# A 48-row layout for half 1's row maxima, a reduce in the top-k, and dummy matmul pairs in layer 1

### What is the reference?

```python
# layer 0, cross-attention
scores = jnp.einsum('bqhd,bkhd->bhqk', q, k) / jnp.sqrt(jnp.float32(D)).astype(h.dtype)
top_s, top_i = jax.lax.top_k(scores, TOPK)            # TOPK = 16 of 77
attn = jax.nn.softmax(top_s, axis=-1)
vg = jnp.take_along_axis(v_bh[:, :, None, :, :], top_i[..., None], axis=3)
# layer 1, self-attention over 2N tokens
s = jnp.einsum('bqhd,bkhd->bhqk', q, k) * scale
s = jnp.where(mask, s, jnp.finfo(s.dtype).min)
a = jax.nn.softmax(s, axis=-1)
return jnp.einsum('bhqk,bkhd->bqhd', a, v)
# layers 2 and 3: the same without the mask
```

### What does the change do?

The order list: the cost of `xturn` in layer 0 no longer names VectorE for odd steps (ScalarE did that copy before as well), the cost of half 1's `wturn` names ScalarE for both copies, and the kernel now does half 1's second copy there. The scheduler gives no gap-filling warm step ahead of layer 1's half 0 maxima; in their place two dummy matmuls stand behind every odd unit of the first 16. Half 1's maxima go into one 48-row layout of 8 heads in place of two of 24 rows with 4 heads: 2 transposes instead of 4, a copy of 48x256 instead of 24x512, 2 DMAs instead of 4. Of the two DMAs of half 0's first set, the second is issued by ScalarE. In layer 1 the negation of the maxima is folded into the split, one instruction less. In the top-k the negated maximum is made by a `tensor_reduce` instead of a `tensor_scalar`.

```diff
--- before.py
+++ after.py
@@ -142,13 +142,13 @@
         c = [(AC, 0.6)]
     if name == "top" and step[-1] % 2:
         c = [(DV, 1.8)]
-    if name == "xturn" and step[-1] % 2:
+    if name == "xturn" and step[-1] % 2 and step[1]:
         c = [c[0], (DV, 0.7)]
     if name == "up":
         c = [(PE, 1.9 if step[1] == 0 else 1.1), c[1]] if step[-1] % 2 == 0 else [c[1]]
         if step[1] == 0:
             c = c + [(DV, 0.48)]
-    if name == "wturn" and step[-1] == 0:
+    if name == "wturn" and (step[-1] == 0 or step[1]):
         c = [c[0], (AC, 0.6)]
     if name == "project" and step[1] == 1:
         c = [(PE, 2.0), (DV, 2.1)]
@@ -503,11 +503,13 @@
         elif ("mask", 8) in seen or ("modulate", 3) in seen and ("mask", 3) not in seen:
             bank = 4
         gap = start - pe_free
-        if engine == PE and bank is not None and step[0] != "max_turn":
+        if engine == PE and bank is not None and step[0] != "max_turn" and step[:3] != ("maxima", 1, 0):
             n = min(MOST, int(gap * (TAIL_FILL if ("attend", 3, 0, 15) in seen else FILL) / WARM_COST))
             if n > 0:
                 s.append(("warm", bank, n, int(("mask", 8) in seen)))
         s.append(step)
+        if step[:3] == ("maxima", 1, 0) and step[3] < 16 and step[3] % 2:
+            s.append(("warm", 0, 2, 1))
         if step == ("project", 0, 0):
             s.append(("warm", 7, 5, 0))
         if step == ("ctx_keys", 0):
@@ -591,11 +593,11 @@
         QS = [sb(f"q_stacked_{g}", [P, J, LG], BF16) for g in range(G)]
         KS = [sb(f"k_stacked_{s}", [P, J, L], BF16) for s in range(2)]
         VA = [sb(f"values_{s}", [P, T, H * 32]) for s in range(2)]
-        mneg = [sb(f"minus_max_{g}", [P, 2 * TG, 2, 4]) for g in range(G)]
+        mneg = [sb("minus_max_0", [P, 2 * TG, 2, 4]), sb("minus_max_1", [P, TG, 2, 8])]
         mnegk = sb("minus_max_first_keys", [P, 2 * TG, 2, 4])
         biased = sb("biased_scores", [P, 2, L], BF16)
-        m3 = [sb(f"max_parts_{g}", [P, 2 * TG, 2, 3, 4], BF16) for g in range(G)]
-        mT = [sb(f"max_rows_{g}", [24, 2, LG], BF16) for g in range(G)]
+        m3 = [sb("max_parts_0", [P, 2 * TG, 2, 3, 4], BF16), sb("max_parts_1", [P, TG, 2, 3, 8], BF16)]
+        mT = [sb("max_rows_0", [24, 2, LG], BF16), sb("max_rows_1", [ROWS, LG], BF16)]
         xmax = [sb(f"cross_max_{g}", [P, TG, H]) for g in range(G)]
         EX = [sb(f"cross_probs_{g}", [P, TG, H * NC]) for g in range(G)]
         room = [sb(f"room_{g}", [P, 4096]) for g in range(G)]
@@ -677,7 +679,7 @@
 
         shared = """first_in consts_in front_w rest_w ada_gates_in ada_in late_w mask_in base silu select_made mod_ps gate_ps mod_in gates_in gate3_in bias_base bias_made prep_dve
             any_made ctx_st ctx_T ctx_LT ctx_k_ps ctx_k_in ctx_bq ctx_row_ps ctx_row_made ctx_row_in ctx_blocks
-            ctx_m_ps ctx_m_in ctx_v_ps ctx_v_in gated mask_made mask_ps mask_in_place a_ready a_used a_minus a_joined
+            ctx_m_ps ctx_m_in ctx_v_ps ctx_v_in gated mask_made mask_ps mask_in_place a_ready a_used a_joined
             b_ready b_exp b_pv stored""".split()
         halves = """x_in ln rs xn xb xnT h f_ps f_rope f_qk f_part f_stack st_act st_dve fv_ps v_in m_part m_ps m_T m_in
             u uT rec on onT oT y_ps x xs_ps x_max x_sub x_e xT p_act p_dve xv up_ps up2_ps gate_out hid w_ps w_max w_sub
@@ -731,13 +733,21 @@
 
             return 2 * PAIRS[j // 2] + j % 2
 
-        def max_at(t, j):
-
-            return TG * (j // 4) + t, j % 4
+        def max_at(g, t, j):
+
+            return (t, j) if g else (TG * (j // 4) + t, j % 4)
 
         def set_range(hs):
 
-            return slice(0, 2 * TG) if hs is None else slice(TG * hs, TG * hs + TG)
+            return slice(0, TG) if hs is None else slice(TG * hs, TG * hs + TG)
+
+        def rows_in(queue, g, hs, i):
+
+            if hs is None:
+                return queue.dma_start(QS[g][64 * i + ROWS:64 * i + ROWS_MAX, :, :],
+                                       mT[g][24 * i:24 * i + 24, :]).then_inc(S["m_in", g], 16)
+            return queue.dma_start(QS[g][64 * i + ROWS:64 * i + ROWS_MAX, 4 * hs:4 * hs + 4, :],
+                                   mT[g][12 * i:12 * i + 12, hs, :]).then_inc(S["m_in", g], 16)
 
         def unit_bank(l, g, u):
 
@@ -789,10 +799,8 @@
                     sp.wait_ge(S["m_T", g], 2 * (l - 1) + hs + 1)
                     if hs:
                         sp.wait_ge(S["m_in", g], 64 * (l - 1) + 32)
-                for h in (range(2) if hs is None else (hs,)):
-                    for i in range(2):
-                        sp.dma_start(QS[g][64 * i + ROWS:64 * i + ROWS_MAX, 4 * h:4 * h + 4, :],
-                                     mT[g][12 * i:12 * i + 12, h, :]).then_inc(S["m_in", g], 16)
+                for i in range(1 if hs == 0 else 2):
+                    rows_in(sp, g, hs, i)
 
             def ctx_row(l):
 
@@ -1030,7 +1038,10 @@
                 a_.activation(WP[g][:, t, :], WP[g][:, t, :], ACT.Exp).then_inc(S["w_e", g], 1)
 
             def wturn(g, t, k):
-                if k == 0:
+                if k and g:
+                    act.wait_ge(S["wT", g], 2 * t + 2)
+                    out_of(WPT[g][:, t, 4:8, :].rearrange("p a n -> p (a n)"), PS[:, BANK_W, :], S["wt_dve", g])
+                elif k == 0:
                     act.wait_ge(S["wT", g], 2 * t + 1)
                     out_of(WPT[g][:, t, 0:4, :].rearrange("p a n -> p (a n)"), PS[:, chain(0, g)[2], :], S["wt_act", g])
 
@@ -1099,9 +1110,12 @@
                 act.wait_ge(S["m_ps", g], l if hs is None else 2 * (l - 1) + hs + 1)
                 src = PS[:, BANK_M[g], :].bitcast(BF16)
                 if hs is None:
-                    out_of(mT[g][:, :, :], src[0:24, 0:2 * LG].rearrange("p (h n) -> p h n", h=2), S["m_T", g])
+                    out_of(mT[g][:, :], src[0:ROWS, 0:LG], S["m_T", g])
                 else:
                     out_of(mT[g][:, hs, :], src[0:24, LG * hs:LG * hs + LG], S["m_T", g])
+                if hs == 0:
+                    act.wait_ge(S["m_T", g], 2 * (l - 1) + 1)
+                    rows_in(act, g, hs, 1)
 
             def scores(l, g, grp):
                 n = unit_b(l, g) // 2 + grp
@@ -1494,7 +1508,7 @@
 
                 dst = PS[:, BANK_M[g], :].bitcast(BF16)
                 for n in range(2 * TG)[set_range(hs)]:
-                    ins = t_.transpose(dst[0:24, P * n:P * n + P],
+                    ins = t_.transpose(dst[0:ROWS if hs is None else 24, P * n:P * n + P],
                                        m3[g][:, n, :, :, :].rearrange("p i r j -> p (i r j)"), identb[:, :])
                 ins.then_inc(S["m_ps", g], 1)
 
@@ -1506,7 +1520,7 @@
                 if grp == 8 and g == 0:
                     pe.wait_ge(S["m_in", g], 64 * l)
                 if u == 0:
-                    pe.wait_ge(S["m_in", g], 64 * l if g else 64 * l - 32)
+                    pe.wait_ge(S["m_in", g], 32 * l if g else 64 * l - 32)
                     if g == 0:
                         front_done(pe, l, 1)
                         pe.wait_ge(S["mask_in_place"], 4)
@@ -1780,7 +1794,7 @@
                     S["w_sub", g], 1)
 
             def wturn(g, t, k):
-                if k:
+                if k and g == 0:
                     dve.wait_ge(S["wT", g], 2 * t + 2)
                     v.tensor_copy(WPT[g][:, t, 4:8, :].rearrange("p a n -> p (a n)"),
                                   PS[:, BANK_W, :]).then_inc(S["wt_dve", g], 1)
@@ -1851,7 +1865,8 @@
                         dve.wait_ge(S["t_e", g], u - 1)
                     elif g:
                         dve.wait_ge(S["t_e", 0], u + 3)
-                    v.tensor_scalar(nm8[:, sl, :], v8[:, 0, :, 0], -1.0, None, ALU.mult).then_inc(S["t_negm", g], 1)
+                    v.tensor_reduce(nm8[:, sl, :], v8[:, 0, :, 0:1], AX.X, ALU.max, negate=True).then_inc(
+                        S["t_negm", g], 1)
                     for h in range(8):
                         v.match_replace(W1[:, h, :], v8[:, 0, h, :], scores_[:, h, :], TAKEN).then_inc(s_, 1)
                 if k == 2:
@@ -1895,19 +1910,19 @@
                 dve.wait_ge(S["a_ready"], n + 1)
                 if l == 1:
                     t, i, j = head_of(u)
-                    row, c = max_at(t, j)
+                    row, c = max_at(g, t, j)
                     if n >= 2:
                         dve.wait_ge(S["a_used"], n - 1)
                     v.tensor_tensor_reduce(biased[:, n % 2, :], scores_, MB[:, TG * g + t, :], 1.0, TAKEN, ALU.add,
                                            ALU.max, mneg[g][:, row, i, c:c + 1]).then_inc(S["a_used"], 1)
                 elif kh is None:
                     t, i, j = head_of(u)
-                    row, c = max_at(t, j)
+                    row, c = max_at(g, t, j)
                     v.tensor_reduce(mneg[g][:, row, i, c:c + 1], scores_, AX.X, ALU.max, negate=True).then_inc(
                         S["a_used"], 1)
                 else:
```

(14 more changed lines are left out.)

### What does the profiler show before the change?

One profiled execution on the slowest core, in us unless ns is written; L12 is line 12 of the kernel. 1 busy time (PEld: TensorE's weight loads), 2 busy tenths in 40 slices (PEclk: granted clock), 3 DMA queues, 4 the chain that ended last, 5 costly groups with the idle time before them and its releaser, 6 DMA issues.

```text
span 544.2 us, 9231 instructions; the slowest of 8 cores (538.2 to 544.2 us)
## 1 busy us (share of the span) xinstructions
PE 457.3 (84%) x3445; PEld 226.5 (42%) x3445; DVE 328.4 (60%) x1132; ACT 257.1 (47%) x551; POOL 69.5 (13%) x89
## 2 busy tenths in 40 slices
PE   8878687759878998989998778896999987789896
PEld 4454553446643222233454534222235555332354
DVE  4656967995677738702675578594027735880372
ACT  3535453743323242466545335535674434448443
POOL 3241244430100000000001210001011011100101
PEclk9999677858988566999999997779599999778998
DMA  8820000000020000000000020000000000000000
GB/s 232 209 97 2 1 1 2 1 1 1 2 96 2 2 1 1 3 3 1 2 0 1 1 97 1 3 0 4 0 2 1 1 1 0 2 1 2 2 1 11
DMA packets 3824, 10.75 MB, mean 20 GB/s; under 512 B 1159, under 2 KB 2244, under 8 KB 3268
## 3 DMA queue, kind: packets, MB, share of 16 engines
q1 hardware_dynamic: 3636, 9.90, 6.1%
q10 hardware_dynamic: 144, 0.26, 0.2%
HBM read 9.87 MB, written 0.13 MB: 18 GB/s over the span
## 4 chain that ended last, share of the span: by engine, by line
PE 46%; DVE 21%; issue 5%; ACT 5%; SPq 1%; POOL 1%; DMA 1%; ACTq 0%; DVEq 0%; POOLq 0%
PE PS L1147 40%; PE PS L1407 3%; DVE minus_max L1906 3%; ACT room L1112 2%; DVE minus_max L1911 2%; DVE minus_max_first_keys L1911 1%; DVE stats L1709 1%; DVE k_stacked L1759 1%; PE PS L1246 1%; PE PS L1360 1%; DVE x_state L1807 1%; DVE hidden L1719 1%; SPq L794 1%; POOL rstd L863 1%; DVE out_rows L1747 1%
## 5 line engine op out<-in xcount | busy, mean ns | idle before, releaser
L1112 ACT ACTIVATE room<-PS 128x512 f32<-128x512 f32 x160 | 86.8, 595 | 74.0 <-PE PS L1147 71.6
L1147 PE MATMUL PS<-k_stacked,q_stacked 64*64 64x64 bf16 (+2 forms) x352 | 64.9, 325 | 14.5 <-DVE minus_max_first_keys L1911 3.5
L1147 PE MATMUL PS<-room,values 128*32 128x256 f32 (+1 forms) x896 | 63.9, 382 | 5.6 <-issue 3.3
L1901 DVE CUSTOM_DVE_ANT_0 biased_scores<-PS,self_bias 128x512 bf16<-128x512 f32 x64 | 40.5, 687 | 15.7 <-PE PS L1147 15.5
L863 POOL TENSOR_TENSOR rstd<-ve,minus_half 128x2 f32<-128x2 f32 (+1 forms) x24 | 16.7, 698 | 254.5 <-DVE ve L1714 254.5
L1147 PE MATMUL PS<-ones_bf 128*128 128x512 bf16 x138 | 43.6, 424 | 5.2 <-DVE vectors L1600 3.0
L1147 PE MATMUL PS<-ctx_products,h_channels 128*128 128x308 f32 x112 | 44.0, 476 | 1.3 <-ACT h_channels L922 1.2
L1147 PE MATMUL PS<-q_stacked,k_stacked 64*128 64x256 bf16 x320 | 37.8, 315 | 8.6 <-ACT room L1112 5.1
L1147 PE MATMUL PS<-hidden,select 64*128 64x256 bf16 x384 | 35.8, 299 | 7.5 <-DVE k_stacked L1759 3.5
L1147 PEld LDWEIGHTS PS<-k_stacked,q_stacked 64*128 64x128 bf16 (+1 forms) x352 | 18.3, 108 | 56.6 <-DVE minus_max L1901 19.5
L922 ACT ACTIVATE room<-PS 77x512 f32<-77x512 f32 (+1 forms) x40 | 23.3, 590 | 29.6 <-PE PS L1407 16.9
(11 more groups left out here) (173 smaller groups left out, 768.5 us busy)
## 6 DMA issues: line engine op xcount, KB each, us to landing
weights<-in_weights SPq DMA_DIRECT2D x3, 1280.0 KB, 6.4
weights<-in_weights SPq DMA_DIRECT2D x1, 1088.0 KB
cross_probs<-in_ada_cols SPq DMA_DIRECT2D x1, 896.0 KB, 15.8
room<-in_ada_gates SPq DMA_DIRECT2D x1, 704.0 KB, 10.5
room_layer<-in_gate_rows SPq DMA_DIRECT2D x1, 704.0 KB, 13.7
out_bias<-in_bias_rows SPq DMA_DIRECT2D x1, 640.0 KB, 17.6
rope<-in_rope SPq DMA_DIRECT2D x1, 512.0 KB, 20.7
q_stacked<-max_rows SPq DMA_DIRECT2D x20, 6.0 KB
```

The source lines that it names most:

```text
L1112: a_.activation(GP[:, n % 3, i, :], PS[:, BANK_B[g][(2 * grp + i) % 3], :], ACT.Exp).then_inc(S["b_exp"], 1)
L1147: return t_.matmul(o, a, m, start=start, stop=stop, **kw)
L1901: v.tensor_tensor_reduce(biased[:, n % 2, :], scores_, MB[:, TG * g + t, :], 1.0, TAKEN, ALU.add, ALU.max, mneg[g][:, row, i, c:c + 1]).th ...
```

### How long did it take before?

| what | value |
|---|---|
| median of 3 runs | 546.73 us |
| the profiled execution's own time | 546.12 us |
| its span on the slowest core (core 1) | 544.2 us |
| spans of the 8 cores | 538.2 to 544.2 us |
| mean granted TensorE clock, by core | 0.868 to 0.889 |
| PE / DVE / ACT / POOL busy | 457.3 / 328.4 / 257.1 / 69.5 us |
| share of the chain that ended last: PE / DVE / ACT | 46% / 21% / 5% |

### What was expected?

VectorE in layer 1's first maxima and the top-k, TensorE in the first attends and DMA waits were taken as limits; 3 + 2.4 + 3.4 + 1 = about 9.8 us, 9 kept for overlap: 546.7 to 537.7, predicted 538 us, range 530 to 545.

### What happened to the run time?

Run time went down by 1.0%.

The kernel after takes 540.45 us (median of 4 runs, 539.2 to 543.84) against 546.34 us for the kernel before on the same chip. The ratio is 0.9899, with a 95% interval of 0.9852 to 0.9946. That is 5.9 us less, where 8.7 us less was forecast.

What follows compares the result with a forecast made beforehand.

Steps and rivals of the forecast that it cites:

- the forecast's 3 us for the clock: Layer 1's first maxima and attends: 16 dummies keep TensorE's granted clock from falling to 0.50; counted at 3 us.
- the 4.4 us for the DMA and its issue: Two terms: half 1's maxima with fewer DMAs and shorter split and copy, 3.4 us; ScalarE's issue, 1 us.
- the new order, counted as zero: Reshuffled order and two copies moved to ScalarE: zero gain; named as a risk on half 1's path.
- Top-k, forecast 2.4 us: Top-k on VectorE: 128x8 tensor_scalar waits for GpSimd's multiply; freed, about 0.17 us instead of up to 1.48; 2.4 us saved.
- The DMA of half 1's maxima, forecast 3.4 us with the shorter split: Layers 1 and 2: two fewer issues on SyncE save about 1.5 us each; shorter split and copy some 0.4 us.
- 1 us for ScalarE's issue: Half 0's second DMA of maxima, issued by ScalarE: 0.7 us or less per layer, 1 us in sum.
- that gap: Layer 1, 180.2 to 184.9 us: no dummy stands there, so the clock can fall after all.

### Why the direction was right and the gain a third smaller than forecast

The forecast was 538 us with a range of 530 to 545, and 540.45 us was measured: 5.9 us less where 8.7 us less was forecast. The main cause of the gain is two of the four parts of the change. With the reduce in the top-k alone the kernel took 0.995 of the time before (0.9906 to 0.9994, 2.7 us less), and with the 48-row layout of half 1's maxima alone 0.9948 (0.9915 to 0.9981, 2.8 us less). Together that is 5.5 of the measured 5.9 us, though the intervals (0.3 to 5.1 us and 1.0 to 4.6 us) leave it open how the gain is divided between them. The other two parts, dummies and order, brought nothing in the kernel as it was changed. The range held although the forecast's 3 us for the clock came to nothing, the 4.4 us for the DMA and its issue to 2.8, and the new order, counted as zero, cost time beside the rest.

- **Top-k, forecast 2.4 us: right in mechanism, and the size agrees.** The 128x8 `tensor_scalar` had taken up to 1.48 us and ended with GpSimd's multiply. The `tensor_reduce` takes 0.15 to 0.17 us in all eight places, even when it starts during such a multiply. With it alone the top-k ended 2.5 us earlier (mean over the cores), and the lead was kept to the first masked maximum (2.8 us). The price of the whole kernel, 2.7 us, is known only to 0.3 to 5.1 us.
- **The DMA of half 1's maxima, forecast 3.4 us with the shorter split, and 1 us for ScalarE's issue: mis-sized.** All of it together measured 2.8 us. In layer 2 TensorE's wait fell by 1.2 us (3.9 to 2.7), not 1.5, since the larger DMA takes 0.3 us longer to land; in layer 1 only 1.1 us of wait had been there to lose. The issue on ScalarE brought nothing in layer 1: from the split's start to the first exponential it took 6.34 us before and 6.10 with the layout alone (means), and 0.2 of these 0.24 us are the folded instruction. There the issue on ScalarE's queue took 1.39 us on core 1, about as long as the two in a row on SyncE's (0.84 and 0.72 us). In layers 2 and 3 it took 0.75 to 0.76 us, and the way from the copy of the maxima to the next exponential became 0.2 us shorter in each, so the issue brought some 0.4 us and not 1.
- **The clock, forecast 3 us: this is the step that failed.** The forecast was that dummies beside the first 16 maxima would leave the attends behind them at a higher clock. The dummies did hold the clock up through these maxima: in 170 to 180 us it was 0.50 to 0.68 before, and 0.89 to 1.00 after on seven of the eight cores. But there VectorE sets the pace, one unit in 0.61 us, and TensorE at half clock nearly kept up: the 16 units took 10.9 us with the dummies, 11.7 with them taken out and 11.2 in the kernel before. What costs is the half clock in the attends, where TensorE holds the chain, and there the clock had fallen again, at about 182 us on core 1, in the stretch of 180 to 184 us that has no dummies. In the first 18 us of the scores it was 0.73 both before and after, and 0.71 with the dummies taken out (means over the cores). The forecast had named that gap and still counted 3 us. Without the dummies the kernel took 0.9895 of the time before, with them 0.9899.
- **That the gap ahead of the scores matters is shown.** With four more pairs of dummies up to the first scores the clock in the first 18 us of the scores went from 0.73 to 0.96 (means over the cores; on core 2 from 0.63 to 1.00 in 184 to 202 us), and the kernel took 0.9795 of the time before (0.9774 to 0.9816), 535.2 us. The gap is not all of it: with the gap left and the old order of layer 0 put back, the clock in these 18 us was 0.88.
- **The reordered steps, counted as zero: zero alone, but a loss of about 4 us beside the rest.** These are the two changed costs and half 1's second window copy on ScalarE. Alone they measured 0.9998 (0.9957 to 1.0039). With them put back as before and all else as in the kernel after, it took 536.4 us, 0.982 of before (0.9798 to 0.9843), against 0.9899 with the new order. The top-k ends 1 us earlier with the new order, but VectorE's mask work now stands ahead of TensorE's turn behind the top-k, so that the first projection of layer 1 starts 0.4 us later, and the two projections run at half clock on most cores: 3.17 and 3.18 us against 2.16 and 2.34 (means). That gave back 2.3 us by the first masked maximum. Another 3.5 us went in layer 1's attends, where the half clock lasts longer. Why the new order lowers the clock in either place is open.

The prices of the parts run alone (0.995, 0.9998 and 0.9948) give 0.9896 as a product, which is what the kernel after measured, and yet they hide this: the reduce and the layout give 0.9898 as a product, but together with the same 16 dummies and the old order 0.982 was measured. So the dummies seem to be worth some 4 us there, where with the new order they were worth nothing, and the forecast's 3 us for the clock would about have been met had the order stayed. That is worked out from the product; the old order with the reduce and the layout but without dummies wasn't run, nor the longer row of dummies with the old order.

### What carries over to other kernels?

Look for the engine that holds the chain in a stretch before paying for TensorE's clock there. Dummies beside a pass that VectorE paces are worth what they carry over to the next stretch that TensorE paces. Here they brought nothing while the last 4 us ahead of the scores were left without them, and over 5 us once they reached up to the first scores. A small VectorE `tensor_scalar` between two SBUF tiles can cost over eight times its length when GpSimd works (here 1.48 us and not 0.17), and a `tensor_reduce` over one element did the same job without waiting. When a static order is made anew, compare the durations of the same matmuls before and after: half-clock ones give back a lead that the engines' busy times don't show. And price a part with the others in place: the new order measured nothing alone and cost 4 us beside the rest.

### What did the runs show that was not expected?

- An issue of the same small DMA takes 0.70 to 0.84 us on SyncE's queue. On ScalarE's it takes 0.75 to 0.76 us in layers 2 and 3, but 1.39 to 1.67 us in layer 1 (core 1: 0.84 against 1.39 us at 181.2 us), so there two queues side by side were hardly faster than one.
- Half clock can last long with TensorE busy all the while. In the kernel before, core 1 stood at 0.50 from 174 to 200 us and was busy for 16.10 of 16.10 us from 184.9 on. By the Trainium skill, page "TensorE: Matmul & The Clock Gate", section "HAM oscillation — how this bites in real kernels", waits between bursts bring the clock down, so that the next burst starts cold. The first scores of the kernel after agree in that they start cold: two 128x512 matmuls at 184.11 us took 1.04 us, against 0.60 at full clock. The waits ahead of them were short on core 1, though, 0.45 and 0.37 us.
- The granted clock of one kernel differs from core to core in the same execution, though all run the same steps. In the kernel after, the mean of 164 to 212 us is 0.77 on core 3 and 0.89 on core 4, and their spans are 542.0 and 528.5 us.
